# Slot fills issued by SyncE, and transposed tokens loaded in three pieces

## The edit

The function that fills the slots moves from ScalarE's program to SyncE's. ScalarE issued one fill in each of the units 4 to 12; SyncE issues fill `t` behind the four `vg` transfers of tile `t`, and the ninth behind the eighth. The transposed tokens come as columns 0 to 255, 256 to 511 and 512 to 1023, each with a semaphore of its own. TensorE computes the compressed queries of the first two pieces, then the keys of tiles 0 to 3, then the queries of the third piece, then the keys of tiles 4 to 7.

```diff
-        ld_xT = [sem("ld_xT0"), sem("ld_xT1")]
+        ld_xT = [sem("ld_xT0"), sem("ld_xT1"), sem("ld_xT2")]
...
+            def fill_slots(g):
+                n = 8 if g < EXPERTS else SPARE
+                if g == 0:
+                    sp.wait_ge(s_meta, 2)
+                rows = xs[g * ROWS_E:g * ROWS_E + n * P].rearrange("(g p) w -> p g w", p=P)
+                to = bc(pad_to[:, g:g + 1], [P, n, XW - HID]) if g < EXPERTS else pad_to[:, EXPERTS:]
+                sp.dma_start(rows[:, :, 0:HID], bc(pad[:].unsqueeze(1), [P, n, HID])).then_inc(ld["pad"], 16)
+                sp.dma_start(rows[:, :, HID:], to).then_inc(ld["pad"], 16)
...
-            for c in range(2):
-                cols = slice(c * 512, (c + 1) * 512)
+            for c, cols in enumerate((slice(0, 256), slice(256, 512), slice(512, 1024))):
                 load(xT_sb[:, :, cols], xT[:, cols].rearrange("(k p) n -> p k n", p=P), ld_xT[c])
...
                     for par in range(2):
                         sp.dma_start(vg[par * 64:par * 64 + 64, t % 2, :, b], vg_tok[b * 64:b * 64 + 64, t % 2, par]) \
                           .then_inc(s_vg[t % 2], 16)
+                fill_slots(t)
+            fill_slots(EXPERTS)
...
-            def fill_slots(g):
...
-                act.dma_start(rows[:, :, 0:HID], bc(pad[:].unsqueeze(1), [P, n, HID])).then_inc(ld["pad"], 16)
-                act.dma_start(rows[:, :, HID:], to).then_inc(ld["pad"], 16)
...
-                if 4 <= n < 4 + EXPERTS + 1:
-                    fill_slots(n - 4)
...
-            for c in range(2):
+            for c, cols in enumerate((slice(0, 256), slice(256, 512), slice(512, 1024))):
                 pe.wait_ge(ld_xT[c], 16)
                 for k in range(KH):
-                    i = mm(ps_q[:, c * 512:(c + 1) * 512], wqc_sb[:, k], xT_sb[:, k, c * 512:(c + 1) * 512],
-                           start=k == 0, stop=k == KH - 1)
-            i.then_inc(s_qc_mm, 1)
-            for t in range(TILES):
-                for k in range(KH):
-                    i = mm(ps_s[:, tok(t)], xT_sb[:, k, tok(t)], wk_sb[:, k], start=k == 0, stop=k == KH - 1)
+                    i = mm(ps_q[:, cols], wqc_sb[:, k], xT_sb[:, k, cols], start=k == 0, stop=k == KH - 1)
+                if c == 2:
+                    i.then_inc(s_qc_mm, 1)
+                if c:
+                    for t in range((c - 1) * KT, c * KT):
+                        for k in range(KH):
+                            i = mm(ps_s[:, tok(t)], xT_sb[:, k, tok(t)], wk_sb[:, k], start=k == 0, stop=k == KH - 1)
             i.then_inc(s_k_mm, 1)
```

## What the kernel has to compute

```python
# attention, 16 heads of 128, per sequence
q = rms(rope(h @ w_qc @ w_qup), q_norm_w)           # w_qc: compressed queries, 256 -> 128
k = rope(rms(h @ w_k, k_norm_w)); v = h @ w_v
p = softmax(concat([where(mask, q @ k.T / sqrt(128), -inf), sink]))
o = sparse_out + p[..., :t] @ v                      # sparse_out: one compressed block per sequence
x = layernorm(x + einsum(o, group_w) @ final_w)
# linear cross attention
r = scan(lambda r, c: decay * r + c * c, ctx)
x = layernorm(x + x * r)
# experts: 8, of which 2 per token, and one shared
shared = sigmoid(x @ gate) * (silu(g) * u @ shared_down)
top_w, top_i = top_k(softmax(x @ gate_w.T), 2)       # weights normalized to sum 1
x = layernorm(x + sum_of_two_experts(x, top_i, top_w) + shared)
```

## Baseline

| what | value |
|---|---|
| time, median of 3 | 276.62 us |
| time of the profiled execution | 276.0 us |
| its span | 273.5 us |
| PE busy | 235.0 us, 86% |
| DVE busy | 175.0 us, 64% |
| ACT busy | 165.1 us, 60% |
| POOL busy | 168.8 us, 62% |
| chain that ended last, by engine | PE 45%, DVE 18%, POOL 15%, ACT 12%, issue 6%, DMA 3% |
| `slots<-pad` (1,024 KB), issue to landing | 4.9 us |
| `sw_dn<-wffn_in` (128 KB), issue to landing | 3.7 us |

### Profiler output for the unedited kernel

The page is one execution under the profiler, slowest core; times in us unless marked ns, Lnnn a source line. Parts: engine busy times, 40 slices in busy tenths (PEclk is TensorE's granted clock), DMA queues, the critical chain, the costliest instruction groups (busy, mean ns, idle before and its releaser), DMA issues.

```text
span 273.5 us, 6098 instructions
## 1 busy us (share of the span) xinstructions
PE 235.0 (86%) x1909; PEld 191.3 (70%) x1925; DVE 175.0 (64%) x408; ACT 165.1 (60%) x544; POOL 168.8 (62%) x187
## 2 busy tenths in 40 slices
PE   6999669797898878689965899999899999999950
PEld 2657456676677766578764687788699999998940
DVE  0357977849999797679688983687333333323781
ACT  2489875989788968688755433332355555552124
POOL 8384867787899697978966986570044444442044
PEclk9999999999999999999999999999999999999995
DMA  6980301208599976556059299323423433113704
GB/s 202 388 297 4 77 0 32 48 15 230 165 239 287 275 202 174 160 147 151 0 115 251 70 244 304 111 82 88 136 85 119 122 120 101 59 58 106 261 17 137
DMA packets 59438, 38.81 MB, mean 142 GB/s; under 512 B 35888, under 2 KB 55088, under 8 KB 59408
## 3 DMA queue, kind: packets, MB, share of 16 engines
q1 hardware_dynamic: 38928, 23.30, 29.8%
q10 hardware_dynamic: 18608, 9.89, 12.3%
q0 software_dynamic: 1872, 5.25, 5.4%
HBM read 18.05 MB, written 16.18 MB: 125 GB/s over the span
## 4 chain that ended last, share of the span: by engine, by line
PE 45%; DVE 18%; POOL 15%; ACT 12%; issue 6%; DMA 3%; ACTq 0%; SPq 0%; POOLq 0%; DVEq 0%
ACT junk L503 5%; PE ps_s L1031 5%; PE ps_p L1078 4%; PE ps_o L1078 3%; PE ps_q L1057 3%; PE ps_q L1058 3%; PE ps_q L1059 3%; PE ps_q L729 3%; ACT xT_sb L512 3%; DMA xT_sb<-xT_in 3%; PE ps_q L731 2%; PE ps_q L730 2%; DVE l_sb L1421 2%; POOL s_sb L1210 2%; POOL s_ex L1203 2%
## 5 line engine op out<-in xcount | busy, mean ns | idle before, releaser
L1261 POOL DMA_INDIRECT picked<-ye,xg x23 | 22.0, 958 | 42.8 <-ACT ye L668 42.5
L503 ACT ACTIVATE junk<-ps_q 128x128 f32<-128x128 f32 x128 | 33.8, 329 | 0.0
L503 ACT ACTIVATION_READ_ACCUMULATOR junk<-ps_q 128x1 f32 x128 | 31.9, 260 | 0.0
L1157 POOL TENSOR_TENSOR q_r<-q_r,nhalf 128x8 f32<-128x8 f32 x16 | 27.9, 1741 | 1.3
L1195 POOL TENSOR_TENSOR qs<-q_a,q_b 128x512 f32<-128x512 f32 x16 | 22.3, 1394 | 10.0 <-DVE q_b L1379 10.0
L492 ACT COPY qs<-ps_q 128x512 f32<-128x512 f32 x32 | 18.4, 593 | 12.5 <-PE ps_q L731 11.1
L1651 DVE TENSOR_TENSOR xg_lo<-ps_t,xg_hi 128x256 fp32r<-128x256 f32 x23 | 9.8, 424 | 24.4 <-ACT xg_hi L647 24.4
L1031 PE MATMUL ps_s<-sw_dn,s_sb 128*128 128x256 f32 (+1 forms) x96 | 24.3, 385 | 0.5 <-DVE s_sb L1640 0.3
L1210 POOL TENSOR_TENSOR s_sb<-s_ex,l_sb 128x512 f32<-128x512 f32 x16 | 18.4, 1149 | 9.4 <-DVE l_sb L1423 9.2
L1254 POOL DMA_INDIRECT slots<-x2x,row x16 | 17.5, 1096 | 9.4 <-DVE row L1518 5.5
L639 ACT ACTIVATE act_g<-ps_q 128x256 f32<-128x256 f32 (+3 forms) x18 | 8.2, 457 | 23.7 <-PE ps_q L731 23.7
(11 more groups left out here) (245 smaller groups left out, 719.4 us busy)
## 6 DMA issues: line engine op xcount, KB each, us to landing
slots<-pad ACTq DMA_DIRECT2D x8, 1024.0 KB, 4.9
vg<-vg_tok SPq DMA_DIRECT2D x32, 128.0 KB, 2.9
xg<-slots SPq DMA_DIRECT2D x23, 136.0 KB, 2.1
yy<-picked SPq DMA_DIRECT2D x4, 512.0 KB, 5.4
sw_raw<-wffn_in SPq DMA_DIRECT2D x6, 256.0 KB, 4.8
e_raw<-wffn_in SPq DMA_DIRECT2D x16, 88.0 KB
xT_sb<-xT_in SPq DMA_DIRECT2D x2, 512.0 KB, 5.7
w_raws<-w_qup_in SPq DMA_DIRECT2D x2, 512.0 KB, 8.2
```

What stands on the lines that cost most here:

```text
L503: nc.scalar.activation(junk[:, c % 2], ps_q[:, h * D:(h + 1) * D], ACT.Square, accum_out=q_ss[:, u % 2, h:h + 1]).then_inc(s_q_ss, 1)
L1157: return nc.gpsimd.tensor_tensor(dst, dst, nhalf[0:rows, 0:dst.shape[-1]], ALU.pow)
L1261: nc.gpsimd.indirect_dma_start(out=picked, out_offset=bass.IndirectOffsetOnAxis(ap=xg[:, i % XB, HID:HID + 1].bitcast(U32), axis=0), in_=y ...
```

## On the chip

New time over old: 1.0141, so slower.

The changed kernel takes 280.11 us (median of four runs, 279.03 to 280.45) against 276.12 us for the kernel before in the same comparison: ratio 1.0141, 95% interval 1.0094 to 1.0189, so about 4 us slower.

The account below looks back on a forecast made before the run. The prediction took no engine to be full around the end of attention, where engines pass short results on and waits decide. Its sum was 276.6 + 2.3 - 0.5 + 0.4 = 278.8 us, range 275.3 to 282.0 us.

Parts of the forecast that it names:

- The down weights land late and hold ScalarE's third split: End of attention: two fills ahead in SyncE's queue, 7.5 us, make the weights land at about 151 instead of 144.8 us.
- The slip that this makes: End of attention: normalization some 1.7 us late, layer norm behind the sums up to 3 us; taken as +2.3 us.
- The first scatter's wait lies inside the other: End of attention: the scatter, waiting for all fills, is held from 150.0 to about 151 us, inside the normalization's slip.
- A gain of 0.5 us on ScalarE: ScalarE's queue in the units that issued fills: nine issues fewer there give perhaps 0.5 us.
- A loss of 0.4 us at the start: Start: compressed queries come about 1 us later, keys end about 0.6 us sooner; +0.4 us.
- The escape, TensorE absorbing the slip: Shared experts' work: TensorE absorbs the slip, or fills overlap the weights, and freed ScalarE slots count; then about 275.8 us.

Follow-up runs that it names:

- the kernel with the fills alone: Against the kernel before, only the fills move to SyncE; the token pieces and the order of queries and keys stay: 280.02 us, ratio 1.0149.
- The kernel with early fills: Against the changed kernel, all fills stay on SyncE, but the later ones are issued with earlier tiles, the ninth with tile 6: 275.88 us, ratio 0.9976.

## Afterwards

### Why the prediction was right, and where its sizes were off

**The main cause.** The kernel became 4 us slower (280.11 against 276.12 us) because the last two of the nine fills were issued by SyncE behind the last `vg` transfers, ahead of the shared experts' down weights and shortly before the first scatter, which needs all fills. Two waits arose side by side. ScalarE waited 7.42 us for the weights at its third split (the copy that takes the high part of a shared expert's weights), and its copies for TensorE stand behind that; GpSimd waited 3.74 us at the first scatter, and the last unit's normalization, which TensorE needs too, stands behind that. With all fills on SyncE but the last one a tile earlier, the kernel took 275.88 us (ratio to before 0.9976, 0.9944 to 1.0008). With the fills left late and both waits taken off the path by reordering, it took 276.05 us (0.999, 0.9959 to 1.0021). With only the weights put ahead of the fills it took 280.34 us, with only the normalization put ahead of the scatter 281.0 us: either wait alone is enough.

**Direction, size and luck.** The forecast was 278.8 us, with 275.3 to 282.0 us as the range. The measured time lies in it, and the loss that was forecast at the end of attention came. The likeliest outcome was put at within 1% (0.48, against 0.42 for slower by more); it came out 1.4% slower. Beside the 2.3 us for the stall the sum had a gain of 0.5 us and a loss of 0.4 us, and neither showed; that they cancelled was luck.

**Step by step.**

- *The down weights land late and hold ScalarE's third split.* Right, and it was the step that decided. The prediction had the split at about 151 us, by 7.5 us of transfers ahead in the queue; it came at 152.85 us, after an entry into this stage that was 0.98 us late already, and at 151.88 us in the kernel with the fills alone, which entered on time. The way was another: most of the delay lies in the issue. SyncE was held for 5.2 us in issuing the second fill, the weights were issued at 149.03 instead of 140.93 us, and the first of them landed 3.8 us after their issue, near the 3.7 us that such a load took before.
- *The slip that this makes, estimated at 2.3 us.* Too small: the whole loss is 4 us. The estimate followed the last exponential through its sums to GpSimd's normalization (1.7 us late), and 2.3 us was taken between this and 3 us for the layer norm behind it, with no row for the choice. For the normalization that was near: it came 3.34 us late, 2.36 us of it beyond the late entry, and 2.37 us late with the fills alone. But that was not the path that ended last. ScalarE's copies for TensorE stand behind the same split, and TensorE idled for 4.45 us for them. A stall of TensorE is not repaid at full speed: the granted clock from 155 to 160 us was 0.66, with the twelve matmuls of one shared expert block spread over 4.21 us instead of 2.63 us (3.68 us with the fills alone). They stand ahead of the last transposes of probabilities, so those started at 159.66 instead of 153.89 us, although the normalization that they need was over at 157.26 us. That 1.6 us is read from the rows; no run takes the clock alone away. The Trainium skill, in "TensorE: Matmul & The Clock Gate", Part 1, says that the engine falls to 1.2 GHz when idle and gives starts 426.7 ns apart for matmuls of 512 columns there, 215.7 ns at 2.4 GHz. The trace has about 430 ns, which agrees, and about 230 ns, some 7% more than the skill's figure.
- *The first scatter's wait lies inside the other.* Right, but it read as harmless, and it was longer than forecast: the scatter came at 153.61 us, not at about 151 us. It was a second gate as strong as the first: with the split on time, GpSimd still stood 4.32 us at the scatter, and the time stayed at 280.34 us.
- *A gain of 0.5 us on ScalarE.* It did not show. The issues had run under ScalarE's own work, as the row of one issue under an exponential suggested: the exponential of unit 8 starts at 97.15 us after and at 97.10 us before. The Trainium skill, in "DMA: Bandwidth & Descriptors", section "Issuing engines are not separate DMA queues", says that issuing from several engines saves only the sequencer's time to start transfers, usually small beside the transfer. On ScalarE that time was worth nothing here, which agrees; on SyncE it was not small: the second of two fills in a row took 5.2 us to issue, and that decided the case.
- *A loss of 0.4 us at the start.* It did not come. With the pieces and the new order alone the kernel took 276.33 us (0.999, 0.9968 to 1.0013). The second half of the queries did start later (9.66 us there, forecast 9.8), but TensorE had been on the keys until about 14 us before, and the queries' low part had been ready at 13.34 us: there was slack on that branch, and the sum had charged it in full.
- *The escape, TensorE absorbing the slip.* About 1 us was made up: the last residual add of the attention stage was 6.0 us late (164.95 against 158.96 us), the first read of scattered rows 4.85 us.

**What stays open.** The profiled execution after the change entered this stage already 0.98 us late (exponential of unit 14 at 144.69 instead of 143.71 us), with a granted clock of 0.79 and 0.87 in the two stretches from 115 to 125 us. So about 1 us of the 4.7 us between the two spans is not shown to come from the two waits. The kernel with the fills alone entered on time, and in that execution the span was 277.1 us, 3.6 us above before; it was the fastest of its four runs (278.95 us, median 280.02 us). The kernel with early fills showed the same dip (0.75 and 0.90), entered 0.41 us late and was as fast as before. Why the clock dipped in some of the kernels was not tried.

### What to carry to other kernels

Before a transfer moves to another engine's program, look at what stands behind it there: not only the bytes in its queue, but the issuing engine itself can be held, and every load behind it starts that much later. Mark the consumers that wait for all of a group of transfers (here one scatter) as well as those that wait for what comes behind them; where two waits end together, removing one shows nothing, and only an experiment that removes both names the cause. And where an issue runs under its engine's own work, as the fills did on ScalarE, little is to be had from moving it.

### What the runs showed of the hardware that was not expected

- Issuing is not of constant cost. After the change a fill's two transfers took 0.63 + 0.69 us to issue when no fill stood right ahead, and 2.61 + 2.60 us right behind another fill; the small transfer in tiny rows held SyncE as long as the large one ahead of it. The down weights behind them landed 3.8 us after their issue: the wait had moved from the queue into the issuing engine. With the fills issued earlier, also two in a row, the second took 2.03 + 2.54 us. What sets the limit, bytes or rows, no run shows.
- The price of TensorE's idle time comes twice. After 4.45 us of idling came the 1.6 us more of one matmul block, and in the kernel with only the weights put first, eight matmuls took 3.78 instead of 1.99 us after idle time, at a granted clock of 0.51.
